# Slot arithmetic, scatter order, first down products and end order in an attention-and-experts kernel

### Which function is being tuned?

```python
x = x + _L0_xattn_ref(_layernorm(x), ctx_2048, itok_BxS_0_1023, ...)
x = x + _L0_attn_ref(_layernorm(x), ...)
x = x + _L0_ffn_ref(_layernorm(x), ...)

def _L0_ffn_ref(x, router_w, router_bias, wg, wu, wd, swg, swu, swd):
    E, F, K = (64, 64, 4)
    flat = x.reshape(b * t, d)
    logits = flat @ router_w
    scores = jax.nn.softmax(logits, axis=-1)
    _, topk_idx = jax.lax.top_k(logits + router_bias, K)
    topk_scores = jnp.take_along_axis(scores, topk_idx, axis=-1)
    topk_scores = topk_scores / topk_scores.sum(axis=-1, keepdims=True)
    comb = jnp.zeros((n, E)).at[jnp.arange(n)[:, None], topk_idx].set(topk_scores)
    g = jax.nn.silu(jnp.einsum('nd,edf->nef', flat, wg))
    u = jnp.einsum('nd,edf->nef', flat, wu)
    routed = jnp.einsum('ne,nef,efd->nd', comb, g * u, wd)
    sg = jax.nn.silu(jnp.einsum('nd,sdh->nsh', flat, swg))
    su = jnp.einsum('nd,sdh->nsh', flat, swu)
    shared = jnp.einsum('nsh,shd->nd', sg * su, swd)
    return (routed + shared).reshape(b, t, d)
```

### Which lines change?

1. The slot arithmetic needs 8 dependent waves instead of 11 ahead of the slots, and what only the next tile needs is done behind them. One table `ids_all` of E + 1 columns replaces two.
2. The last tile has slots (`slot_last`) and row numbers (`row_last`) of its own, and the last tile but one a normed buffer of its own. On GpSimd the last tile's four token scatters now come before the row numbers of tiles 6 and 7 (`("c", 1, 7)`, `("c", 2, 6)`, `("c", 2, 7)`); before, tile 6's row numbers came ahead of tile 7's tokens.
3. SyncE loads token quads 0 and 1, then the row table, then quads 2 and 3.
4. The down products of quad 0 and their copy come in quad 0, ahead of the wait for the row table, instead of in quad 1.
5. `TAIL_ORDER` is a new list. The result tiles are loaded in `LOAD_ORDER` and summed in a new `RES_ORDER`.

```diff
@@ -81,19 +81,21 @@
          ("s", 0), ("x", 9.5), ("a", 3), ("s", 1), ("x", 10), ("c", 2), ("x", 11), ("b", 4), ("s", 2), ("a", 4),
          ("x", 12.5), ("b", 5), ("s", 3), ("a", 4.5), ("b", 6), ("a", 4.6), ("x", 12), ("x", 14), ("b", 6.5),
          ("x", 13), ("x", 15), ("a", 4.7), ("b", 7), ("a", 5), ("x", 16), ("b", 7.5), ("b", 9), ("x", 17), ("a", 6)]
-TAIL_ORDER = [("y", 18, 7), ("b", 1, 6), ("a", 0, 7), ("u", 0), ("a", 0.5, 7), ("c", 1, 5), ("b", 2, 6), ("a", 1, 7),
-              ("a", 2, 7), ("g", 0), ("f", 0), ("h", 0), ("b", 3, 6), ("g", 1), ("a", 3, 7), ("a", 4.5, 7),
-              ("a", 4.6, 7), ("a", 4, 7), ("b", 4, 6), ("u", 1), ("b", 5, 6), ("b", 6, 6), ("a", 4.7, 7),
-              ("b", 6.5, 6), ("u", 2), ("f", 1), ("a", 5, 7), ("b", 7, 6), ("g", 2), ("f", 2), ("b", 7.5, 6),
-              ("h", 1), ("c", 2, 5), ("h", 2), ("a", 6, 7), ("d", 0), ("b", 1, 7), ("b", 9, 6), ("b", 2, 7),
-              ("b", 3, 7), ("u", 3), ("g", 3), ("r", 0), ("c", 1, 6), ("b", 4, 7), ("g", 4), ("b", 5, 7), ("f", 3),
-              ("d", 1), ("h", 3), ("b", 6, 7), ("b", 6.5, 7), ("g", 5), ("b", 7, 7), ("c", 2, 6), ("d", 2), ("u", 4),
-              ("f", 4), ("f", 5), ("r", 1), ("b", 7.5, 7), ("r", 2), ("u", 5), ("b", 9, 7), ("d", 3), ("h", 4),
-              ("h", 5), ("d", 4), ("r", 3), ("w", 0), ("r", 4), ("d", 5), ("ids", 0), ("eid", 0), ("r", 5), ("w", 1)]
+TAIL_ORDER = [("y", 18, 7), ("b", 1, 6), ("a", 0, 7), ("u", 0), ("a", 0.5, 7), ("b", 2, 6), ("b", 3, 6), ("a", 1, 7),
+              ("a", 2, 7), ("a", 4.5, 7), ("a", 3, 7), ("a", 4.6, 7), ("g", 0), ("a", 4, 7), ("f", 0), ("b", 4, 6),
+              ("g", 1), ("a", 4.7, 7), ("b", 5, 6), ("b", 6, 6), ("b", 6.5, 6), ("u", 1), ("a", 5, 7), ("c", 1, 5),
+              ("b", 7, 6), ("b", 7.5, 6), ("g", 2), ("f", 1), ("f", 2), ("h", 0), ("a", 6, 7), ("h", 1), ("u", 2),
+              ("c", 2, 5), ("b", 9, 6), ("b", 1, 7), ("g", 3), ("b", 2, 7), ("d", 0), ("u", 3), ("b", 3, 7),
+              ("c", 1, 6), ("f", 3), ("b", 4, 7), ("r", 0), ("h", 2), ("b", 5, 7), ("h", 3), ("g", 4), ("b", 6, 7),
+              ("d", 1), ("b", 6.5, 7), ("b", 7, 7), ("w", 0), ("f", 4), ("r", 1), ("b", 7.5, 7), ("c", 1, 7),
+              ("u", 4), ("b", 9, 7), ("h", 4), ("d", 2), ("g", 5), ("r", 2), ("u", 5), ("f", 5), ("ids", 0),
+              ("h", 5), ("d", 3), ("c", 2, 6), ("r", 3), ("eid", 0), ("d", 4), ("r", 4), ("d", 5), ("r", 5),
+              ("c", 2, 7), ("w", 1)]
 E_PRE = 6
 
 PE_TILES = (6, 7, 5)
-RES_ORDER = (0, 6, 1, 7, 2, 3, 5, 4)
+LOAD_ORDER = (0, 1, 6, 2, 7, 3, 5, 4)
+RES_ORDER = (0, 1, 2, 6, 3, 7, 4, 5)
 PICKS = 12
 WAVES = 12
 
@@ -217,10 +219,12 @@
         ones_b = sb("ones_b", [P, P], BF16)
         slot_f = sb("slot_f", [P, TOPK])
         row_now = sb("row_now", [P, TOPK])
+        row_last = sb("row_last", [P, TOPK])
         row_of = sb("row_of", [NBLK * CAP // P, P])
         row_u = sb("row_u", [P, NBLK * CAP // P], U32)
         gate_j = sb("gate_j", [P, TOPK, NT])
         slot_now = sb("slot_now", [P, TOPK], U32)
+        slot_last = sb("slot_last", [P, TOPK], U32)
 
 
         taken = sb("taken", [P, 3 * E + 2])
@@ -228,8 +232,8 @@
         blocks_all = taken[:, 3 * E:3 * E + 1]
         eid_col = taken[:, 3 * E + 1:3 * E + 2]
         wk = sb("wk", [P, 8, E])
-        ids_all, old_all = (big[:, 3 * GW + 2 * WQ + NT * E * n:3 * GW + 2 * WQ + NT * E * (n + 1)].rearrange(
-            "p (t e) -> p t e", t=NT) for n in range(2))
+
+        ids_all = big[:, 3 * GW + 2 * WQ:3 * GW + 2 * WQ + NT * (E + 1)].rearrange("p (t e) -> p t e", t=NT)
         chosen_now = sb("chosen_now", [P, E], BF16)
         block_1 = sb("block_1", [P, 1])
         eid_i = sb("eid_i", [1, P], I32)
@@ -349,8 +353,14 @@
         def is_last(t):
             return isinstance(t, int) and t == NT - 1
 
+        def slots_of(t):
+
+            return slot_last if is_last(t) else slot_now
+
         def normed(t):
 
+            if isinstance(t, int) and t == NT - 2:
+                return rt_b[:, 0:D // R, :].rearrange("p h r -> p (h r)")
             return xn[:, :] if is_last(t) else rn[:, :]
 
         def halves(buf):
@@ -474,10 +484,12 @@
             load_own(4)
             load_own(5)
             sp.wait_ge(scattered, 16 * TOPK * NT)
-            for g in range(QBUF):
-                load_tokens(sp, g)
+            load_tokens(sp, 0)
+            load_tokens(sp, 1)
             sp.wait_ge(row_set, 16 * TOPK * NT)
             sp.dma_start(row_of[:, :], row_units).then_inc(ld_r, 16)
+            load_tokens(sp, 2)
+            load_tokens(sp, 3)
             sp.wait_ge(eid_ready, 1)
             for g in range(NQ):
                 if g + WBUF < NQ:
@@ -486,7 +498,7 @@
             for k in range(QBUF):
                 sp.wait_ge(st_y[k], 16 * QB * (NQ // QBUF))
             done(sp, "q_xT_pe", NQ - 1)
-            for t in RES_ORDER:
+            for t in LOAD_ORDER:
                 sp.dma_start(res_blk[t], y_rows[P * TOPK * t:P * TOPK * (t + 1), :].rearrange("(p j) d -> p (j d)", j=TOPK)).then_inc(
                     ld_res(t)[0], 16)
             for t in RES_ORDER:
@@ -612,31 +624,30 @@
 
             def r_scatter(t):
                 pool.wait_ge(zero_done, 16 * ZEROS + 16)
-                pool.wait_ge(S["r_slot"], WAVES * t + WAVES)
+                pool.wait_ge(S["r_slot"], WAVES * t + 9)
 
                 n = int(is_last(t))
                 g.tensor_tensor(held_p[:, n:n + 1], half_neg[:, :], half_neg[:, :], ALU.mult)
                 for j in range(TOPK):
                     g.indirect_dma_start(
-                        out=xs, out_offset=bass.IndirectOffsetOnAxis(ap=slot_now[:, j:j + 1], axis=0),
+                        out=xs, out_offset=bass.IndirectOffsetOnAxis(ap=slots_of(t)[:, j:j + 1], axis=0),
                         in_=normed(t), in_offset=None).then_inc(scattered, 16)
 
             def r_rows(t):
-                g.tensor_scalar(row_now[:, :], row_now[:, :], float(P * TOPK), None, ALU.add).then_inc(zeroed, 1)
+                rows = row_last if is_last(t) else row_now
+                g.tensor_scalar(rows[:, :], row_now[:, :], float(P * TOPK), None, ALU.add).then_inc(zeroed, 1)
                 pool.wait_ge(zeroed, t + 13)
                 g.tensor_tensor(held_p[:, 2:3], half_neg[:, :], half_neg[:, :], ALU.mult)
                 for j in range(TOPK):
                     g.indirect_dma_start(
-                        out=row_table, out_offset=bass.IndirectOffsetOnAxis(ap=slot_now[:, j:j + 1], axis=0),
-                        in_=row_now[:, j:j + 1], in_offset=None).then_inc(row_set, 16)
+                        out=row_table, out_offset=bass.IndirectOffsetOnAxis(ap=slots_of(t)[:, j:j + 1], axis=0),
+                        in_=rows[:, j:j + 1], in_offset=None).then_inc(row_set, 16)
 
             run_tiles(pool, {
                 ("x", 1): x_first, "s": s_zeros,
                 ("a", 0): a_rstd, ("a", 2): a_qbd, ("a", 3): a_resb, ("b", 3): r_rstd,
 
                 ("c", 1): r_scatter, ("c", 2): r_rows})
-            r_scatter(NT - 1)
-            r_rows(NT - 1)
 
             for gq in range(NQ):
                 k = gq % QBUF
@@ -839,7 +850,7 @@
                 step(2, v.bn_aggr(mv[:, 2, :], stats[:, 2, :]))
                 step(3, v.tensor_scalar(rstd[:, 2, 0:1], mv[:, 2, 1:2], EPS, None, ALU.add))
                 done(dve, "r_rstd", t)
-                if not is_last(t):
+                if not isinstance(t, int) or t < NT - 2:
                     done(dve, "r_T_pe", t - 1)
                     if not isinstance(t, int) or t > 0:
                         dve.wait_ge(scattered, 16 * TOPK * t)
@@ -858,8 +869,9 @@
                 dve.wait_ge(ld_r, 32)
                 dve.wait_ge(su_ev, SETUP)
                 logits_t = bank(7)[:, D:D + E]
+                v.tensor_tensor(biased[:, :], logits_t, rb_sb[:, :], ALU.add).then_inc(S["r_pick"], 1)
                 v.tensor_copy(logit[:, t, :], logits_t).then_inc(S["r_pick"], 1)
-                step(6, v.tensor_tensor(biased[:, :], logits_t, rb_sb[:, :], ALU.add))
+                dve.wait_ge(S["r_pick"], PICKS * t + 5)
                 v.memset(held[:, :], 0.0)
                 step(7, v.max(top_v[:, :], biased[:, :]))
                 v.memset(held[:, :], 0.0)
@@ -883,7 +895,8 @@
                 def wave(n, *ins):
                     ins[-1].then_inc(S["r_slot"], 1)
                     dve.wait_ge(S["r_slot"], WAVES * t + n)
-                cnt, rank, more, new, ids, diff, over, slot = (wk[:, n, :] for n in range(8))
+                cnt, rank, more, new, over, slot, own, diff = (wk[:, n, :] for n in range(8))
+                old, ids = ids_all[:, t, 0:E], ids_all[:, t, 1:E + 1]
                 local, add = (bank(6)[:, E * n:E * n + E] for n in range(2))
                 if part == 0:
                     done(dve, "r_rank_pe", t)
@@ -894,32 +907,36 @@
 
                     wave(2, v.tensor_tensor(more, cnt, room_of, ALU.is_gt),
```

(45 more changed lines are left out.)

### Where does the old version spend its time?

How to read it: one execution, slowest core, us unless ns; L and a number is a source line. 1 busy time by engine, 2 the same in 40 slices (tenths; PEclk the granted TensorE clock), 3 DMA queues, 4 the chain that set the end, 5 groups by cost and what they waited for, 6 DMA issues and landing times.

```text
span 448.1 us, 11228 instructions
## 1 busy us (share of the span) xinstructions
PE 404.4 (90%) x4287; PEld 344.2 (77%) x4287; DVE 286.0 (64%) x804; ACT 152.7 (34%) x291; POOL 186.1 (42%) x245
## 2 busy tenths in 40 slices
PE   4999999999999999999999999999658999997933
PEld 3867788879879789799798798888557888885722
DVE  1266455679778778778688697486774755545117
ACT  2124335344353453453453452533022223221100
POOL 4921020030470460550641632807531777777700
PEclk9999999999999999999999999999969999999969
DMA  8942990000100100103600175618184999991065
GB/s 257 345 111 110 393 393 27 23 4 23 49 3 26 47 0 23 47 0 119 232 0 0 47 205 162 243 10 320 47 236 141 358 378 380 376 368 30 2 253 215
DMA packets 45394, 67.27 MB, mean 150 GB/s; under 512 B 7993, under 2 KB 39881, under 8 KB 44336
## 3 DMA queue, kind: packets, MB, share of 16 engines
q1 hardware_dynamic: 32512, 51.59, 33.6%
q0 software_dynamic: 5632, 8.43, 5.4%
q10 hardware_dynamic: 7216, 6.79, 4.9%
HBM read 48.63 MB, written 22.07 MB: 158 GB/s over the span
## 4 chain that ended last, share of the span: by engine, by line
PE 51%; POOL 18%; issue 15%; DMA 7%; DVE 4%; ACT 2%; ACTq 1%; POOLq 1%; SPq 0%; DVEq 0%
PE ps L1204 10%; POOL token_results L648 8%; PE ps L1348 6%; PE ps L1326 6%; PE ps L1365 5%; POOL row_of_slot L629 3%; PE ps L1300 3%; PE ps L1290 3%; POOL expert_tokens L620 3%; PE ps L1427 3%; PE ps L1381 2%; PE ps L1533 2%; DMA row_of_slot<-row_now,slot_now 2%; PE ps L1405 2%; DMA seg_i<-in_seg_dram 2%
## 5 line engine op out<-in xcount | busy, mean ns | idle before, releaser
L587 POOL TENSOR_TENSOR rstd<-rstd,half_neg 128x1 f32<-128x1 f32 x8 | 4.5, 558 | 123.9 <-DVE rstd L695 123.9
L648 POOL DMA_INDIRECT token_results<-is_all,row_u x32 | 31.5, 983 | 25.1 <-DVE is_all L995 15.9
L629 POOL DMA_INDIRECT row_of_slot<-row_now,slot_now x32 | 32.6, 1020 | 8.6 <-issue 8.3
L1472 PE MATMUL ps<-xT,big 128*128 128x256 f32 x128 | 30.9, 394 | 1.7 <-DVE OT L995 1.7
L1096 ACT ACTIVATE pool_b<-pool_b 128x1024 f32<-128x1024 f32 x16 | 16.9, 1057 | 43.5 <-DVE pool_b L764 43.5
L1326 PE MATMUL ps<-early,queries 64*64 64x128 f32 x1024 | 31.6, 272 | 0.0
L620 POOL DMA_INDIRECT expert_tokens<-rn,slot_now x28 | 28.3, 1009 | 7.6 <-issue 7.6
L761 DVE TENSOR_REDUCE x_max<-ps 128x8 f32<-128x1024 f32 x16 | 19.5, 1218 | 18.5 <-PE ps L1326 18.5
L1326 PEld LDWEIGHTS ps<-early,queries 64*64 64x64 f32 x1024 | 27.8, 133 | 3.6 <-issue 3.6
L1348 PEld LDWEIGHTS ps<-kv_nat,xpT 128*128 128x128 f32 x256 | 29.2, 192 | 1.5 <-issue 1.5
L1348 PE MATMUL ps<-kv_nat,xpT 128*128 128x65 f32 x256 | 30.1, 276 | 0.1
(11 more groups left out here) (271 smaller groups left out, 986.1 us busy)
## 6 DMA issues: line engine op xcount, KB each, us to landing
expert_tokens<-big SPq DMA_DIRECT2D x8, 1024.0 KB, 11.0
big<-in_experts_dram SPq DMA_DIRECT2D x2, 1536.0 KB
xpT<-expert_tokens ACTq DMA_DIRECT2D x6, 512.0 KB
big<-in_experts_dram SPq DMA_DIRECT2D x16, 192.0 KB
early<-in_ctx_dram SPq DMA_DIRECT2D x8, 256.0 KB, 2.9
big<-in_w_o_dram SPq DMA_DIRECT2D x1, 2048.0 KB
early<-in_experts_dram SPq DMA_DIRECT2D x1, 1536.0 KB
queries<-in_experts_dram SPq DMA_DIRECT2D x1, 1536.0 KB
```

The costliest lines, as they stand in the source:

```text
L629: g.indirect_dma_start(out=row_table, out_offset=bass.IndirectOffsetOnAxis(ap=slot_now[:, j:j + 1], axis=0), in_=row_now[:, j:j + 1], in_o ...
L648: g.indirect_dma_start(out=y_rows, out_offset=bass.IndirectOffsetOnAxis(ap=row_u[:, u:u + 1], axis=0), in_=y_blk[k][:, j * D:(j + 1) * D], ...
L1472: last = m.matmul(bank(2 * part + k)[:, 2 * P * n:2 * P * n + 2 * P], w[:, k, c, P * n:P * n + P], xT[:, c, 2 * v:2 * v + 2, :], start=(c ...
```

### What were the times without the change?

| | us |
|---|---|
| median of 3 runs | 451.2 (448.23 to 451.95) |
| profiled execution, its own time | 449.9 |
| span of its trace | 448.1 |
| busy: PE / DVE / ACT / POOL | 404.4 / 286.0 / 152.7 / 186.1 |
| granted TensorE clock, mean: 0 to 320 us / 320 to 330 / 330 to 340 / 340 to 400 | 1.00 / 0.87 / 0.79 / 1.00 |
| POOL busy, 345 to 400 us | about 0.76 of each stretch |

### Faster or slower?

Change in run time: -0.77%.

The changed kernel takes 446.5 us (median of 7 runs, 444.74 to 448.12), the kernel before 449.43 us (7 runs beside it, 448.23 to 451.95). The ratio is 0.9923, with a 95% interval of 0.990 to 0.9947: 2.4 to 4.5 us less. The profiled execution of the changed kernel has a span of 443.0 us against 448.1; with 444.74 us it was the fastest of its seven runs, so its trace shows more of a gain (5.1 us) than the medians do (2.9 us).

The account below looks back on a forecast made before the run. The prediction took GpSimd's unbroken train of 64 indirect DMAs, its start and the sum behind it, to set the end. Terms of +0.5 and -2.2 us gave -1.7 us: 449.5 us, range 445.5 to 452.5.

Parts of the forecast that it names:

- the last tile's tokens go out at 314.0 us: Last tile's token scatters on GpSimd: own slots, one shared product less and shorter arithmetic move the first from 317.74 to 314.0 us.
- tokens first costs the table four issues, 5.25 us, so the table and quad 1 come 1.5 us later: Ahead of quad 1: tile 6's four row issues now follow the tokens, putting table and quad 1 at about 340.3 us.
- the order on GpSimd is a trade: GpSimd's scatters before the quads: tokens go out earlier, but four row issues, 5.25 us, then stand behind them.
- TensorE reaches quad 0 some 4 us earlier, which buys nothing: Start of quad 0 on TensorE: some 4 us earlier, with no gain in time.
- the fifth scatter follows quad 1's start by 10 to 11 us, and the early down products pay some of the loss back: Second quad's result scatters: quad 1's way is 1.1 us shorter, so the fifth issue comes at 350.3 to 351.3 us.
- the end gives back about 2 us of the 3.11 us wait: Behind the last scatter: VectorE no longer waits 3.11 us for TensorE's first sum; the end counts -2.2 us in the sum.
- +0.5 us for the quads: Fifth result scatter: zero to 1 us lost through the later table, entered in the sum as +0.5 us.
- -2.2 for the end: Final sums on VectorE: the shorter wait for TensorE's first sum, entered in the sum as -2.2 us.

### Why was the prediction right in direction and range, and wrong in its sum?

**The main cause.** The kernel's last quarter runs at the pace of GpSimd, which issues 64 indirect DMAs of results ("scatters") one behind the other, four for each quad, and from the fifth on without a pause: TensorE had the last quad's products done at 407.3 us, 15 us before GpSimd issued the last scatter. The fifth one came 3.4 us earlier (346.48 instead of 349.90, with the different starts of the two traces taken off), because quad 1 of the experts started 3.4 us earlier. The end, behind the last scatter, became about 1.0 us shorter. Together that is 4.4 us, inside the 2.4 to 4.5 us that the times give but above their 2.9 us in the median; the traced run of the changed kernel was its fastest.

**What made it earlier** are several parts of the change at once, since quad 1 waits for two things: the table of row numbers, and quad 0's own products on TensorE. With the token loads of quads 2 and 3 put back ahead of the table, the table came late, quad 1 started 2.4 us later, and the fifth scatter came 3.0 us later. With the last tile's slots in the shared buffer, quad 0's tokens came late and the fifth scatter 2.0 us later than with a buffer of its own, 1.6 of them because the tokens went out later. With quad 0's down products put back into quad 1, quad 1 started at about the same time (0.4 us later), but TensorE had idled 2.35 us ahead of the table, did quad 1's first products in 3.36 instead of 1.97 us, and the fifth scatter came 2.0 us later. The three sum to more than 3.4: quad 1 takes the later of its two conditions, so each of them holds it up alone, and the third works behind quad 1's start. The load order alone, in the kernel before, moved the fifth scatter by 1.3 us and the time by nothing that can be measured (ratio 0.999, 0.9967 to 1.0013).

**Forecast: the last tile's tokens go out at 314.0 us.** Right: 313.37. The shared product moved behind the ranks and the shorter slot arithmetic were put at 2.3 us together, with the logits' row maximum taken off; with equal starts the slots were reduced 2.4 us earlier. No run took these parts one by one.

**Forecast: tokens first costs the table four issues, 5.25 us, so the table and quad 1 come 1.5 us later.** This step failed. The last row issue came 1.06 us later (1.5 with the different starts taken off), but I then carried the way from it to quad 1 over from the kernel before unchanged, 10.3 us. It measured 5.5 (329.56 to 335.05): 2.3 instead of 5.2 us until the table's load was issued, and at most 3.2 instead of 5.1 from there to quad 1. The diff loads quads 2 and 3, 512 KB each, behind the table, and I gave that part no term. From the last row issue to the table's load it took 5.2 us in the kernel before and 5.0 with these loads put back in front in the changed kernel; in four traces with the loads behind the table it took 2.1 to 3.1, and 4.2 and 4.6 in the two where the last row numbers went out earlier, while the loads of quads 0 and 1 were still running. In the kernel before, the DMA engines were busy 0.99 of that time, and 0.09 with the load order alone changed. In the changed kernel, with the loads put back, the engines were nearly idle by then (0.17 in the first 2.3 us) and the landing was late all the same, so how the loads delay it is shown only in part. The term that I left out is worth 3.0 us at the fifth scatter, more than the whole forecast of 1.7 us.

The Trainium skill says in "DMA: Bandwidth & Descriptors", section "Queues, rings and completion order", that each DMA engine goes round the queues that have work for it and drains a whole packet of one before it turns to the next. The trace of the kernel before agrees with it: from 330 to 332.2 us 96 packets of GpSimd's queue ran among those of the token loads, and the last row number counted as landed at 333.71. With the loads put back in the changed kernel the last row scatter's packets had no load beside them from 331.2 us on, and it landed as late, which this does not explain. Which packets stood in front of which was not measured.

**Forecast: the order on GpSimd is a trade.** I held that the tokens could only come early at the row numbers' cost. None was found. With tile 6's row numbers put back ahead of the last tile's tokens, the tokens went out as early as in the changed kernel, because GpSimd had sat idle there for 5.6 us; the table's load was issued 4.3 us earlier, and the time stayed (ratio 0.9933 against 0.9923, the intervals nearly the same). What had held the tokens up before was the shared slot buffer, as forecast, and not the place in the list: with the buffer shared again they went out 1.6 us later.

**Forecast: TensorE reaches quad 0 some 4 us earlier, which buys nothing.** Right in the time, 324.24 instead of 328.35 us, and wrong in what it buys: in the changed kernel quad 0's products and the table are ready almost together, right ahead of quad 1. In the kernel before, quad 0's products had ended at 336.72 us, only 1.9 us ahead of the table, so any gain beyond 1.9 us had to come from both, and 3.4 us came.

**Forecast: the fifth scatter follows quad 1's start by 10 to 11 us, and the early down products pay some of the loss back.** It measured 11.4. The products did what was said, but quad 2's tokens, now loaded behind the table, held TensorE up for 0.87 us; where they came in time, with the row numbers first and with the old end order, it was 10.5. Where the down products were put back it was 13.0 us; quad 1's first products, at a granted clock of 0.59, took 1.4 us longer there.

**Forecast: the end gives back about 2 us of the 3.11 us wait.** Right in kind, too large: 1.0 us in the mean of eight traces, three with the old order and five with the new. The wait for TensorE fell to 0.56 us, but VectorE then waited 1.28 us for the load of its third tile.

**The sum.** The forecast was +0.5 us for the quads and -2.2 for the end; the traces gave -3.4 and -1.0. The direction came out right, and the time within the range, by an end that was put too high and a middle that had the wrong sign. That is luck and not understanding: the range, 445.5 to 452.5 us, also held the 449.43 us of the kernel before.

What stays open: each timed interval is about as wide as the parts it should tell apart, so the sizes of the parts rest on one trace each, and two traces of the same code up to the last scatter differed by 1.2 us at quad 1's start and by 0.3 us at the fifth scatter; the putting back of the old end order cost 2.8 us in the times and 1.1 in the trace, and the difference has no explanation. The normed buffer of the last tile but one, the shorter slot arithmetic and the new list of steps were not tried by themselves.

### What carries over to other kernels?

Where a stage waits for several things, write down for each when it would be ready if the others were not there; a gain in one alone is then cut off at the next, as that of the load order was in the kernel before. Small transfers that somebody waits for belong ahead of bulk loads that are needed later, and a reordering of loads in a diff deserves a term of its own. Moving ready work into a wait can pay for more than the work: here, without the down products ahead of the table, the next products ran at a granted clock of 0.59. Before a difference between two traces is explained, look how far two traces of the same code lie apart.

### What did the runs show of the hardware?

Behind four row scatters, with one 512 KB load (issued by ScalarE) beside them, the load that depends on them started 2.3 us after the last issue; with two more such loads issued ahead it was 5.0 us, though the DMA share in the first 2.3 us of that was 0.17 against 0.12. The table's own load of 32 KB reached TensorE after 4.9 us in the kernel before, after 2.7 us with the token loads put back ahead of it in the changed kernel, and after at most 3.0 us in the changed kernel.

TensorE's clock was granted at 0.51 in the mean from 324 to 331 us in the changed kernel, which is nearly all of it at 1.2 instead of 2.4 GHz, after a wait of 2.17 us ahead of quad 0 and shorter ones before. Quad 0's first 32 products took 3.68 us there, the same products of quad 1, at the full clock, 1.97. After waits of 2.35 us (no down products ahead of the table) and 2.80 us (token loads put back) quad 1's first products ran at 0.59 and 0.68 in the mean and took 3.36 and 2.83 us; after the wait of 1.92 us in the kernel before they ran at 1.00.
